# The last weighing of a state-space scan, split between VectorE and GpSimd, with new warm matmuls and a new order of turns

**Profile.** One profiled execution on the slowest core, in us unless ns is written; L12 is line 12 of the kernel. 1 busy time (PEld: TensorE's weight loads), 2 busy tenths in 40 slices (PEclk: granted clock), 3 DMA queues, 4 the chain that ended last, 5 costly groups with the idle time before them and its releaser, 6 DMA issues.

```text
span 168.5 us, 3611 instructions; the slowest of 8 cores (166.5 to 168.5 us)
## 1 busy us (share of the span) xinstructions
PE 147.7 (88%) x1382; PEld 119.4 (71%) x1382; DVE 124.0 (74%) x337; ACT 74.9 (44%) x202; POOL 39.6 (24%) x57
## 2 busy tenths in 40 slices
PE   7985398997896996999997999989799899889993
PEld 2565384894483793989885689676399779888992
DVE  3157999989989995678966998886975665537561
ACT  3284987717976780234341072261052444333220
POOL 6100365460877466200203001001200200100000
PEclk9999879999999999999999999999959999999999
DMA  3899999997100000000000000000000000000001
GB/s 92 216 291 266 329 328 345 325 344 284 48 4 0 4 2 0 0 4 0 4 2 4 0 0 4 0 2 0 6 0 0 4 0 0 4 0 0 0 4 31
DMA packets 2195, 12.40 MB, mean 74 GB/s; under 512 B 377, under 2 KB 1026, under 8 KB 1666
## 3 DMA queue, kind: packets, MB, share of 16 engines
q1 hardware_dynamic: 2032, 12.14, 23.1%
q10 hardware_dynamic: 146, 0.03, 0.1%
HBM read 12.04 MB, written 0.13 MB: 72 GB/s over the span
## 4 chain that ended last, share of the span: by engine, by line
PE 33%; issue 17%; DVE 11%; POOL 4%; ACT 1%; DVEq 0%; POOLq 0%
PE ps L460 31%; DVE swept L1012 2%; POOL rstd L921 2%; PE ps L639 1%; DVE x_res L1199 1%; POOL swept L940 1%; DVE ps L1004 1%; PE ps L474 1%; DVE late L1106 1%; POOL scores L949 1%; DVE xn L995 1%; DVE stats L988 1%; DVE scores L1125 0%; DVE row_max L1124 0%; DVE Kx L1049 0%
## 5 line engine op out<-in xcount | busy, mean ns | idle before, releaser
L460 PE MATMUL ps<-xT,pack_moe 128*128 128x128 f32 x256 | 36.1, 287 | 0.8 <-ACT xT L791 0.4
L460 PEld LDWEIGHTS ps<-xT,pack_moe 128*128 128x128 f32 x256 | 32.4, 199 | 3.1 <-issue 2.9
L940 POOL TENSOR_TENSOR swept<-swept,c_copy 128x512 f32<-128x512 f32 x16 | 20.4, 1272 | 32.4 <-DVE swept L1012 29.6
L813 ACT ACTIVATE decay<-late,pack_mamba 128x128 f32<-128x128 f32 x64 | 20.3, 395 | 5.7 <-DVE late L1035 5.7
L921 POOL TENSOR_TENSOR rstd<-var_eps,half 128x1 f32<-128x1 f32 x12 | 6.6, 549 | 61.2 <-DVE var_eps L990 61.2
L1012 DVE TENSOR_TENSOR_SCAN swept<-decay,ps 128x512 f32<-128x512 f32 x16 | 19.5, 1220 | 1.7 <-DVE ps L1004 0.5
L1199 DVE SCALAR_TENSOR_TENSOR x_res<-ps,gate,x_res 128x128 f32<-128x128 f32 x32 | 11.1, 348 | 10.9 <-PE ps L460 9.6
L460 PE MATMUL ps<-swept,ident 128*128 128x256 f32 x54 | 15.0, 408 | 0.6 <-POOL swept L940 0.6
L791 ACT COPY xT<-ps 128x128 f32<-128x128 f32 x12 | 3.2, 267 | 27.4 <-PE ps L474 27.4
L460 PE MATMUL ps<-pack_moe,pack_front 128*128 128x128 f32 x96 | 14.2, 284 | 0.7 <-DVE x_res L1199 0.6
L460 PE MATMUL ps<-pack_moe,swept 128*128 128x128 f32 x96 | 13.7, 279 | 1.0 <-DVE x_res L1199 0.9
(11 more groups left out here) (162 smaller groups left out, 259.0 us busy)
## 6 DMA issues: line engine op xcount, KB each, us to landing
pack_moe<-in_moe SPq DMA_DIRECT2D x1, 4120.0 KB, 37.1
pack_moe<-in_moe SPq DMA_DIRECT2D x1, 3076.0 KB, 24.7
pack_attn<-in_attn SPq DMA_DIRECT2D x1, 1088.0 KB, 14.2
pack_keys<-in_keys SPq DMA_DIRECT2D x1, 1024.0 KB, 12.2
pack_attn<-in_attn SPq DMA_DIRECT2D x1, 514.0 KB, 26.0
pack_front<-in_steps SPq DMA_DIRECT2D x1, 512.0 KB, 7.9
pack_attnx<-in_attnx SPq DMA_DIRECT2D x1, 385.0 KB, 15.5
pack_shape<-in_shape SPq DMA_DIRECT2D x1, 326.0 KB, 11.1
```

Of the source, the lines that this page charges most:

```text
L460: return pe.matmul(out_ap, lhsT, rhs, start=start, stop=stop)
L813: ins = act.activation(decay[:, s % RING, i, c, :], delta[:, c, cols(t)], ACT.Exp, scale=a_neg[:, c, n:n + 1])
L940: pool.tensor_tensor(weighed[:, s % RING], state[:, s % RING], c_rows, ALU.mult).then_inc(hc_done[t], 1)
```

**Old kernel.**

| what | value |
|---|---|
| time, median of 3 runs | 171.29 us (170.56 to 171.69) |
| profiled execution, its own time | 170.19 us |
| its span, slowest core (core 5) | 168.5 us |
| spans of the 8 cores | 166.5 to 168.5 us |
| PE busy | 147.7 us (88%), 1382 matmuls |
| DVE busy | 124.0 us (74%) |
| ACT busy | 74.9 us (44%) |
| POOL busy | 39.6 us (24%) |
| warm matmuls (128x512 bf16) | 40 |
| mean granted TensorE clock, core 5 | 0.980 |

**Reference program.**

```python
x = x + _L0_attn_ref(_layernorm(x), ...)            # Mamba: conv, scan over 64 steps, 256 channels x 16 states
x = x + _L0_xattn_ref(_layernorm(x), ctx, mask, ..) # cross attention, 16 heads of 64
x = x + _L0_ffn_ref(_layernorm(x), ...)             # 8 experts, top 2, 128 -> 2x256 -> 128
x = x + _L1_attn_ref(_layernorm(x), ...)            # causal attention with rotary positions
x = x + _L1_xattn_ref(_layernorm(x), ctx, ctx, ...) # causal cross attention
x = x + _L1_ffn_ref(_layernorm(x), ...)             # 8 experts, top 2, 128 -> 512 -> 128
```

```python
def step(h, inp):
    u_t, d_t, b_t, c_t = inp
    h = jnp.exp(d_t[:, :, None] * a) * h + d_t[:, :, None] * b_t[:, None, :] * u_t[:, :, None]
    y_t = jnp.einsum('bds,bs->bd', h, c_t)
    return (h, y_t)
...
y = ys.transpose(1, 0, 2)
y = y + u * D_param
y = y * jax.nn.silu(x_gate)
return y @ out_proj_w
```

**Modification.** The last weighing of each scan (step 7) is cut by states: GpSimd weighs the second state, VectorE the first in a new step `weigh_last`. TensorE waits for each half by itself and adds VectorE's first. `WARM` has other steps and counts: 40 warm matmuls there in place of 28, beside the 12 at the start, which stay. Each of them has its bank by the whole step, with a few early ones in banks 4 and 5 of the other stream. `TURNS` is new for all four engines. Two pairs of semaphores are merged (`bc_done` is one, `gateT_done` is counted in `b2_done`).

```diff
@@ -154,6 +154,8 @@
             if s // 2 + 1 < STEPS // 2:
                 steps.append(("spread", t, s // 2 + 1))
         steps += [("scan", t, s), ("weigh", t, s)]
+        if s == STEPS - 1:
+            steps.append(("weigh_last", t))
         if t == 0 and s == STEPS - 1:
             steps += [("keys0", t, 0), ("keys0", t, 1)]
         steps.append(("add", t, s))
@@ -189,20 +191,20 @@
 
 TURNS = {
     "tensor": (
-        1, 1, 3, 1, 2, 1, 1, 1, 2, 3, 6, 1, 3, 1, 5, 3, 1, 1, 2, 2, 3, 1, 2, 3, 1, 1, 3, 1,
-        1, 3, 1, 1, 7, 1, 2, 1, 1, 1, 1, 1, 1, 2, 2, 3, 2, 1, 1, 1, 1, 1, 2, 1, 1, 1, 1, 4,
-        1, 1, 1, 1, 2, 2, 1, 1, 1, 1, 3, 1, 1, 2, 1, 1, 3, 1, 1, 3, 1, 1, 1, 1, 2, 1, 1, 1,
-        1, 2, 2, 1, 1, 3, 1, 1, 1, 1, 2, 17, 1, 2),
+        2, 2, 2, 2, 2, 1, 3, 2, 6, 1, 4, 1, 4, 5, 4, 1, 1, 2, 3, 2, 1, 1, 3, 1, 1, 3, 1, 1,
+        7, 1, 2, 1, 1, 1, 1, 1, 1, 2, 2, 3, 2, 1, 1, 1, 1, 1, 2, 1, 1, 1, 1, 3, 2, 1, 2, 3,
+        1, 1, 2, 1, 1, 1, 2, 2, 3, 2, 2, 1, 1, 3, 1, 1, 1, 1, 2, 2, 1, 2, 2, 1, 1, 3, 1, 2,
+        2, 1, 1, 16, 1, 2),
     "scalar": (
-        4, 1, 4, 2, 3, 1, 2, 4, 1, 2, 2, 1, 1, 1, 1, 1, 2, 1, 2, 2, 2, 1, 1, 1, 1, 1, 3, 1,
-        3, 2, 2, 1, 1, 1, 2, 2, 1, 2, 1, 1, 1, 2, 1, 1, 2, 1, 1, 2, 1, 1, 1, 1, 1, 1, 4, 1,
-        1, 1, 2, 1, 1, 3, 3, 2, 2, 5, 2, 11),
+        5, 1, 1, 1, 1, 1, 2, 3, 4, 3, 2, 1, 3, 2, 1, 1, 2, 1, 1, 2, 2, 1, 2, 2, 6, 1, 1, 2,
+        1, 1, 1, 1, 1, 1, 1, 1, 1, 2, 1, 1, 1, 2, 2, 2, 2, 2, 1, 1, 2, 1, 2, 1, 2, 1, 2, 2,
+        2, 2, 3, 3, 1, 2, 1, 2, 1, 8, 1, 4),
     "gpsimd": (
-        8, 3, 1, 2, 1, 1, 1, 1, 1, 3, 3, 1, 1, 2, 1, 1, 1, 2, 2, 1, 1, 5, 1),
+        5, 1, 4, 2, 1, 3, 2, 4, 4, 3, 1, 2, 1, 1, 2, 1, 1, 4, 1, 1),
     "vector": (
-        6, 1, 4, 2, 1, 1, 2, 1, 1, 2, 6, 4, 5, 1, 1, 3, 4, 1, 2, 2, 2, 1, 1, 1, 2, 1, 7, 1,
-        2, 3, 2, 1, 2, 4, 1, 2, 2, 2, 1, 5, 2, 5, 1, 1, 2, 2, 1, 2, 4, 1, 1, 2, 2, 1, 4, 2,
-        2, 1, 1, 2, 2, 6, 1, 7, 1, 5, 1, 2),
+        7, 1, 3, 1, 1, 1, 3, 1, 1, 3, 6, 5, 5, 1, 1, 3, 4, 2, 2, 2, 2, 1, 3, 1, 6, 1, 3, 3,
+        2, 1, 2, 4, 1, 2, 2, 1, 1, 4, 2, 5, 1, 2, 1, 1, 2, 2, 1, 1, 1, 1, 2, 1, 1, 2, 1, 1,
+        5, 2, 1, 1, 2, 2, 1, 1, 1, 5, 1, 2, 1, 10, 1, 2),
 }
 
 
@@ -210,20 +212,44 @@
 
 
 WARM = {
-    ("gate_y", 0): 6,
-    ("norm", 0, 1): 3,
-    ("norm", 0, 2): 1,
-    ("probs", 0, 0, 0): 4,
-    ("queries0", 0, 0): 2,
-    ("scores1", 0, 1, 0): 3,
-    ("scores1", 1, 1, 0): 4,
+    ("context", 1, 0): 2,
+    ("keys0", 1, 0): 6,
+    ("keys0", 1, 1): 1,
+    ("norm", 0, 1): 1,
+    ("norm", 0, 2): 6,
+    ("norm", 0, 3): 1,
+    ("norm", 1, 2): 1,
+    ("norm", 1, 3): 2,
+    ("norm", 1, 4): 2,
+    ("norm", 1, 5): 2,
+    ("out1", 0, 2): 2,
+    ("out1", 1, 2): 2,
+    ("probs", 0, 0, 1): 1,
+    ("project1", 0): 1,
+    ("project1", 1): 2,
+    ("scores1", 0, 1, 0): 1,
+    ("spread", 0, 1): 1,
     ("turn_out", 0, 2): 3,
-    ("values0", 0, 0): 2,
+    ("up", 0, 1, 0): 3,
 }
 WARM_START, WARM_TURN, WARM_INPUT, WARM_CONV = 9, 1, 2, 0
 WARM_COLUMNS = 512
-WARM_BANK = {"gate_y": 2, "queries0": 2, "scores0": 0, "probs": 2, "values0": 0, "up": 0, "project1": 0, "scores1": 1, "values1": 2,
-             "turn_out": 3, "out1": 0, "queries_x": 0}
+WARM_BANK = {
+    ("gate_y",): 2, ("norm", 1): 0, ("norm", 2): 3, ("norm", 3): 1, ("norm", 4): 1, ("norm", 5): 1, ("queries0", 0): 2, ("scores0", 0): 0,
+    ("probs", 0, 0): 2, ("probs", 0, 1): 3, ("values0", 0): 0, ("up", 0, 0): 0, ("up", 1, 0): 0, ("project1",): 0,
+    ("scores1", 1, 0): 1, ("scores1", 1, 1): 2, ("scores1", 2, 0): 1, ("scores1", 2, 1): 2, ("values1", 1, 0): 2, ("values1", 1, 1): 3,
+    ("values1", 2, 0): 2, ("values1", 2, 1): 3, ("turn_out", 1): 3, ("turn_out", 2): 3, ("out1", 1): 0, ("out1", 2): 0, ("queries_x",): 0,
+}
+WARM_EARLY = {("steps", 0): 4, ("keys0", 1, 0): 5, ("keys0", 1, 1): 5, ("context", 1, 0): 4, ("spread", 0, 1): 4}
+
+
+def warm_bank(name, t, *args):
+
+    step = (name, t, *args)
+    if step in WARM_EARLY:
+        return WARM_EARLY[step]
+    return BANKS * t + WARM_BANK[(name, *args)] if (name, *args) in WARM_BANK else None
+
 
 
 def run(engine, parts):
@@ -362,10 +388,11 @@
         inproj_done, conv_mid, conv_done, u_ready, gate_ready = signals("inproj_done conv_mid conv_done u_ready gate_ready")
         wstep_ready, const_ready = signals("wstep_ready const_ready")
 
-        z_done, bc_done, split_ready, soft_step, delta_ready = by_stream("z_done bc_done split_ready soft_step delta_ready")
+        z_done, split_ready, soft_step, delta_ready = by_stream("z_done split_ready soft_step delta_ready")
+        bc_done = signal("bc_done")
         b_spread, c_spread, c_copied, decay_ready, bu_done, scan_done, hc_done, y_added = by_stream(
             "b_spread c_spread c_copied decay_ready bu_done scan_done hc_done y_added")
-        yg_ready, mamba_done = by_stream("yg_ready mamba_done")
+        yg_ready, mamba_done, last_weighed = by_stream("yg_ready mamba_done last_weighed")
 
         bias0_ready = signal("bias0_ready")
         [normed_dve] = by_stream("normed_dve")
@@ -378,7 +405,7 @@
 
         route_done, route_read, top_ready, tope_ready, gate_w = by_stream("route_done route_read top_ready tope_ready gate_w")
         up_done, tanh_done, h0_done, h1_act, h1_dve, down_done, acc_done = by_stream("up_done tanh_done h0_done h1_act h1_dve down_done acc_done")
-        gateT_done, gateT_ready, b2_done, b2_added = by_stream("gateT_done gateT_ready b2_done b2_added")
+        gateT_ready, b2_done, b2_added = by_stream("gateT_ready b2_done b2_added")
         dve_step = signal("dve_step")
         warm = sb("warm", [P, WARM_COLUMNS], BF16)
         warm_ready = signal("warm_ready")
@@ -467,7 +494,7 @@
             def keep_warm(name, t, *args):
                 count = WARM.get((name, t, *args), 0)
                 if count:
-                    fill(at(t, norm_bank(args[0]) if name == "norm" else WARM_BANK[name]), count)
+                    fill(bank(warm_bank(name, t, *args)), count)
 
             def norm(t, l):
                 pe.wait_ge(xn_ready[t], l + 1)
@@ -522,7 +549,7 @@
                 if t == 0:
                     pe.wait_ge(loaded["mamba"], 16)
                     pe.wait_ge(u_ready, NC)
-                    step_inputs(t).then_inc(bc_done[t], 1)
+                    step_inputs(t).then_inc(bc_done, 1)
                     pe.wait_ge(wstep_ready, 1)
                     step_rates(t).then_inc(z_done[t], 1)
                     turn_ctx()
@@ -591,9 +618,12 @@
 
             def add_states(t, s):
 
-                pe.wait_ge(hc_done[t], summed_by(t, s))
+                if s < STEPS - 1:
+                    pe.wait_ge(hc_done[t], summed_by(t, s))
                 pieces = PAIR if t == 0 or s >= SUMMED else 1
                 for i in range(pieces):
+                    if s == STEPS - 1:
+                        pe.wait_ge((last_weighed[t], hc_done[t])[i], (1, summed_by(t, s))[i])
                     ins = mm(at(t, 0, NC * P), ident, weighed[:, s % RING, i].rearrange("p c t -> p (c t)"), s == 0 and i == 0,
                              s == STEPS - 1 and i == pieces - 1)
                 ins.then_inc(y_added[t], 1)
@@ -748,7 +778,7 @@
                 b = GATE_SLOT % RING
                 pe.wait_ge(b2_loaded, 16)
                 pe.wait_ge(gate_w[t], 2)
-                pe.transpose(at(t, b, P)[0:E], gate[:, t, :], ident).then_inc(gateT_done[t], 1)
+                pe.transpose(at(t, b, P)[0:E], gate[:, t, :], ident).then_inc(b2_done[t], 1)
                 pe.wait_ge(gateT_ready[t], 1)
                 mm(at(t, b)[:, P:2 * P], gateT[:, cols(t)], b_2[:]).then_inc(b2_done[t], 1)
 
@@ -839,6 +869,7 @@
                     act.wait_ge(hc_done[t], weighed_by(t, 2 * (g - 1) - 1))
                 elif t == 1:
                     act.wait_ge(hc_done[0], STEPS)
+                    act.wait_ge(last_weighed[0], 1)
                 act.copy(c_copy[:, g % 2].rearrange("p i t -> p (i t)"), at(t, 1)).then_inc(c_copied[t], 1)
 
             def queries0(t, j):
@@ -889,7 +920,7 @@
                     ins.then_inc(h1_act[t], 1)
 
             def expert_bias(t):
-                act.wait_ge(gateT_done[t], 1)
+                act.wait_ge(b2_done[t], 1)
                 act.copy(gateT[:, cols(t)], at(t, GATE_SLOT % RING, P)[0:E]).then_inc(gateT_ready[t], 1)
 
 
@@ -936,6 +967,10 @@
                     pool.wait_ge(y_added[t], s - RING + 1)
                 elif t == 1:
                     pool.wait_ge(y_added[0], STEPS)
+                if s == STEPS - 1:
+                    row = c_copy[:, s // 2 % 2, 2 * PAIR - 1:2 * PAIR].to_broadcast([P, NC, P])
+                    pool.tensor_tensor(weighed[:, s % RING, 1], state[:, s % RING, 1], row, ALU.mult).then_inc(hc_done[t], 1)
+                    return
                 c_rows = c_copy[:, s // 2 % 2, s % 2 * PAIR:(s % 2 + 1) * PAIR].unsqueeze(2).to_broadcast([P, PAIR, NC, P])
```

(14 more changed lines are left out.)

**Outcome.** The kernel now needs 1.1% more time.

The changed kernel is slower: over 20 runs each its median is 171.77 us against 170.61 us before, and the ratio of the runs is 1.0111 with a 95% interval of 1.0084 to 1.0137. Some runs of most of these kernels are several per cent longer, with one die slower than the other; ratios leave them out, medians over all runs do not.) The profiled execution has a span of 169.8 us on its slowest core, core 1, against 168.5 us; over the 8 cores the spans are 167.8 to 169.8 us against 166.5 to 168.5 us.

The account below looks back on a forecast made before the run. Bounds: the chain ending each scan, warm matmuls ahead of stream 0's gate product, and TensorE's work and clock behind 66 us. Sum: 0.55 + 1.0 - 0.4 + 0.9 - 1.2 + 1.0 = 1.85 us gained, 169.5 us, range 166.8 to 172.2.

Parts of the forecast that it names:

- The split, 0.5 to 0.6 us off the end of stream 1's scan: End of stream 1's scan: halving GpSimd's weighing and starting the first sum under its half takes 0.5 to 0.6 us off.
- Stream 0 gains 1.0 us by its shorter way through gate and mix, stream 1 loses 0.4 us: After stream 0's scan: six warm matmuls ahead of the gate product go; 1.0 us gained, 0.4 us lost for stream 1.
- The fall of the clock at 122 to 126 us: Late TensorE work: the dip costs about 1.7 us; warm matmuls ahead of the norms may remove it, half counted, 0.9 us.
- Warm matmuls cost 1.2 us: Ten more warm matmuls in the second half, 2.4 us in all; about half falls into waits, 1.2 us is paid.
- new late turns gain 1.0 us: Reordered turns of the two later stages: a guess of 1.0 us gained.
- Behind 66 us TensorE is nearly always busy, so what matters there is its amount of work and its clock: Third bound, behind 66 us: TensorE's amount of work and clock decide; no separate size.
- The rival that was named: Dip moves to another full stretch, ten warm matmuls paid whole, order blocks queues 1 us: 173 us; slower by over 1% 0.18.

**Why the prediction was wrong.**

Forecast was 169.5 us, 1.05% faster; measured was 1.1% slower (171.77 us against 170.61 us, ratio 1.0111, 1.0084 to 1.0137).

**The main cause of the loss** was in no term of the sum. The new order of turns leaves TensorE idle for 1.72 us up to 30.0 us, where it waited 0.74 us on two cores before and not at all on the other six, and its granted clock then falls to 0.5 at 28 to 38 us on all eight cores of the profiled execution. The step-rate matmuls and state sums in front of the end of the first scan are in that stretch, so from the last scan step of stream 0 to the addition of its sum it takes 6.85 us in place of 4.93 us. With six warm matmuls put in that idle stretch and nothing else changed, the fall was gone on every core, that piece took 4.71 us, and the kernel 169.92 us, ratio to before 1.0009 (0.9976 to 1.0041) in place of 1.0111. That run also sizes the rest: forecast and measurement are 2.2% apart, filling that wait takes back 1.0%, and the other 1.1 to 1.2% is forecast gain that did not come even with the clock up. That the turns and not the warm matmuls brought it on is seen from three runs: with the old turns and the split it came on no core, with the new turns and the old warm matmuls on all eight, and with the new turns and without the ten new early warm matmuls on all eight too. The Trainium skill, page "TensorE: Matmul & The Clock Gate", Part 1, tells of a gate with two states, 1.2 and 2.4 GHz, set by how busy the engine has lately been. This case's traces agree with both: the granted clock is 1.00 or 0.50, and in the 2 us ahead of the fall on core 1 TensorE was busy for 0.29 us.

The steps of the prediction, in its order:

- **The split, 0.5 to 0.6 us off the end of stream 1's scan: right.** From the end of the scan to the addition it takes 2.04 us after and 2.57 us before; with the split alone 2.05 us. GpSimd's half took 0.96 us while VectorE's half of 0.43 us ran beside it, not the 0.73 us counted, so the weighing gave 0.30 us (from 1.26 us); the first sum, now under GpSimd's half, gave the other 0.22 us (from the end of GpSimd's half to the addition 1.01 us in place of 1.23 us). In the whole time the split alone is too small to be told (ratio 1.0023, 0.9984 to 1.0061).
- **Stream 0 gains 1.0 us by its shorter way through gate and mix, stream 1 loses 0.4 us: both sizes about right, but the 1.0 us was no time of the kernel.** From the addition to stream 0's next normalised rows it takes 4.60 us in place of 5.73 us, so 1.13 us is gained. The scan of stream 1 starts later, its first step 3.46 us behind the addition in place of 1.57 us, and has made up most of it by its end, which comes 24.44 us behind the addition in place of 24.16 us, so 0.28 us is lost. But stream 0 does not keep its gain. Its rows behind the cross attention stand in VectorE's order right behind the gating of stream 1, and come 0.80 us after the addition of stream 1's sum both before and after; from the first of the two sets of rows to the second stream 0 needs 22.68 us in place of 21.80 us. VectorE is busy for 7.5 of every 8 us from 40 to 64 us before the change, so it has little room for another order. This is read from the rows; no run tested it. From the addition to the rows behind the cross attention the change gains 0.25 us. The split alone gains 0.51 us there, so the new turns and warm matmuls lose 0.26 us, where 0.6 us of gain was counted for this part beside the split. A shorter chain of one stream is not shorter time when its next step stands behind the other stream.
- **The fall of the clock at 122 to 126 us, counted by half with 0.9 us: it went, but it was two cores' fall.** It was read from the slowest core. In that profile only cores 5 and 7 of eight had it. It cost core 5 about 1.6 us (101.94 us against 100.35 us from the rows behind the cross attention to the end). The change took it away on both, and this set off part of the loss on the slowest core.
- **Warm matmuls cost 1.2 us and new late turns gain 1.0 us, together 0.2 us lost: the sum near by luck, both terms wrong.** Behind 66 us `WARM` has 28 warm matmuls in place of 11, so 17 more and not ten. From the rows behind the cross attention to the end, cores without a late fall take 100.32 us before and 100.83 us after, 0.5 us lost. With the split, the old warm matmuls and the new turns it is 101.6 us, against 100.4 us with the old turns, so the turns cost 1.2 us where a gain of 1.0 us was guessed. Against that run the change, with its 17 more warm matmuls and the others in new places, takes 0.8 us less (100.8 us), where a cost of 1.2 us was counted. Why it takes less is not shown.
- **The step that failed** is "Behind 66 us TensorE is nearly always busy, so what matters there is its amount of work and its clock", as it stood: the clock was looked at only there, and a fall in the first 66 us was put at nothing. Before the change the clock fell there on all eight cores too, between 15 and 26 us, and that cost little: from the first to the last scan step of stream 0 it is 15.7 to 16.3 us with this fall, and 16.15 us in the change without it. The new turns put a wait of TensorE of 1.72 us just ahead of the work that the end of the first scan waits for, and with the fall behind it that piece takes 1.9 us longer. The second step that failed is the 1.0 us of stream 0, above, which was added up as time of the kernel; the third is the sign of the late turns. The rival that was named, a fall that "merely moves to another full stretch of TensorE", with 173 us, had the mechanism; it had the wrong fall. Of its other two parts, 1 us lost by the new order is near the 1.2 us of the later stages, and warm matmuls paid whole were not seen.

What is left open: why the fall between 15 and 26 us is gone in the change. Without the ten early warm matmuls it is back on five cores of eight, where it makes the scan of stream 0 0.7 to 0.9 us longer, so they have a part in it, but the other three had none. All counts of falls are of one profiled execution for each kernel. Over 15 executions of the change 18 of 120 cores had a mean granted clock of 1.00, so a core does not always fall; the slowest core had 0.96 or 0.97 in 14 of the 15.

**What to carry to other kernels.**

Before turns or warm matmuls are moved, list for all cores where TensorE's clock falls, what TensorE did just before, and whether anything waits for it there; in these runs a fall cost time only where something waited for TensorE. A wait of TensorE that leads into full work on the path is worth filling with warm matmuls; filling it with real work pays only if the engines that read that work do not wait for it in their own order. And before a gain of one stream goes into the sum, look in the order of each engine what the stream's next step stands behind: here it stood behind the other stream, and the gain was gone.

**What the runs showed of the hardware.**

In the change 1.72 us of waiting by TensorE, with 0.41 us shortly before, came ahead of a fall of its granted clock to half on all eight cores, and the fall lasted 6.8 us on seven of them and 3.4 us on core 3. In the kernel before, at the same place, 0.74 us of waiting on two cores was followed by none. The same kernel behaves differently from core to core: with six more warm matmuls put about 3 us ahead of the wait, three cores fell and five did not, and before the change two of eight fell at 120 to 128 us. What a fall costs depends on its place: nothing at 55 to 62 us (27.27 us without and 27.28 us with it for the stretch around it), 0.4 us at 41 to 44 us, 0.7 to 0.9 us at 20 to 25 us with the new turns, and 1.6 us at 122 to 126 us before the change. Over 15 executions of the change, 120 cores, those with a mean clock of 1.00 (18 of them) had spans of 166.7 us in the mean, those with 0.98 (43) 167.6 us, and those with 0.97 (54) 168.9 us; three more at 0.96 had 170.9 us and two at 0.99 had 169.2 us. The time is that of the slowest of eight, so it is nearly always one with falls: a kernel that is quick on its best core (166.1 us) still takes its time from its unluckiest.

GpSimd's half of the weighing, 128x256 fp32 read from the scan's states, took 0.96 us while VectorE read its own half of the same states beside it. GpSimd's sum of the same shape took 0.73 us; that is another operation, so whether the two engines hold each other up was not shown.
